# The first part of W_in, fetched through ScalarE's queue after x's first half, in a Mamba-2 and mixture-of-experts layer

## The chip, the cores and the metric
The kernel runs on one Trainium2 chip, on all eight cores, each with one of eight sequences and a copy of all weights. The cores exchange nothing. The metric is device microseconds of the slowest core; lower is better.

## The reference
Each core has x of 512 tokens by 256 and computes, in float32,

```python
x = x + layernorm(mamba2(layernorm(x)))
x = x + layernorm(moe(layernorm(x)))
```

`mamba2` is a projection, a causal convolution of four taps, a scan in chunks with four heads of 128 and a state of 64, a gate and a projection back:

```python
zxbcdt = u @ W_in                      # 256 x 1156: z 512, x 512, B and C 128, dt 4
z, xBC, dt = split(zxbcdt)
dt = softplus(dt + dt_bias)
x, B, C = split(silu(causal_dwconv(xBC, conv_w, conv_b)))
y = ssd(x * dt, -exp(A_log) * dt, B, C) + x * D
y = rmsnorm(y * silu(z)) * norm_w
return y @ W_out
```

`moe` has 16 routed experts of width 176, four of them chosen for each token, and a shared expert of width 704 with a gate of its own. Only the very first step matters here: layernorm(x) and its product with W_in.

## The kernel before, in words
Each engine has its own program, written out in order, and they meet through semaphores. A product of float32 matrices is made of three passes of TensorE: both sides are split into a high part (rounded by a copy) and a low part (what is left of the raw value), and high by high, high by low and low by high are added in PSUM (`three`, L1169 to L1173). So each weight has to be fetched, copied to its high part and subtracted to its low part before its product is complete.

W_in is fetched in four parts, W_IN_PARTS (L28): part 0 has the 132 last columns (B, C and dt; 528 bytes a row, 132 KB), parts 1 and 2 have 256 columns of x each (256 KB), part 3 has the 512 columns of z (512 KB). x (512 KB) is fetched in two halves of 256 tokens. All tiles have 128 partitions.

SP's program (L320 on) issues, without any wait: x's two halves (L325, x_loaded0 and x_loaded1), the four parts of W_in (L327, win_loaded0 to win_loaded3), W_out (L328, 512 KB), the gates' weights (L329, 18 KB, rows of 72 bytes) and the index (L330). Then it waits until GpSimd has made all four low parts (L340), and goes on with the weights of the experts. ScalarE issues one DMA, `small` (L509, 20.5 KB: convolution taps, biases and the like), as its first instruction.

The start on the other engines:
- VectorE: in_stats(0) (L770) waits for x's first half; L773 takes its statistics, L778 turns them into mean and variance. L787 and L789 centre and scale the first half (L789 waits for ScalarE's root), then the same for the second half with L773, L791 and L793. L784 (low_x) makes the low part of the transposed x from PSUM, for each half.
- ScalarE: after `small` it works on aneg (L512, L514). in_scale(0) (L525, L527) takes the root of the variance when mv0_done is there, L533 scales the odd quarter, L537 (high_x) copies the transposed half out of PSUM as its high part. The order is in_scale(0), scale_x_odd(0), high_x(0), in_scale(1), scale_x_odd(1), high_win(1), high_x(1), high_win(2). high_win(i) (L516 to L519) waits for win_loaded of part i and makes its high part. Then come the first step of the convolution (L551) and what follows.
- GpSimd: sets constants, then high_win_first (L393 to L396) waits for win_loaded0 and makes the high part of part 0, L404 makes the low part of each part, and after part 0 L412 and L413 put the dt columns together (wdt_both).
- TensorE: eight filling matmuls (L1185), whose result nobody reads, then two more when x's statistics are there and one after the root; turn_input(0) (L1180) transposes the first half of x; three more filling matmuls. Then it waits for win_hi_first (the high part of part 0) and for xt_hi of the first half. The short projections follow in this order: B and C of the first half with win_hi (L1217), the transposes of the second half (L1180), L1217 with win_lo (waits for win_lo_done) and with xt_lo, dt with wdt_both (L1222, waits for wdt_done), and the same for the second half, which needs xt_hi_done and xt_lo_done of that half. Right behind them comes the first long matmul: project(p_x[0]) with L1171 to L1173, 512 columns each, which needs win_lo of part 1. From there on TensorE works nearly without a gap to the end.

Of the kernel before, what the change touches and what calls it, by code (L numbers as in the profile page):

```python
# [14 lines left out]
P = 128  # L15
# [12 lines left out]
W_IN_PARTS = [slice(2 * D_INNER, W_IN_COLS), slice(D_INNER, 3 * D_INNER // 2), slice(3 * D_INNER // 2, 2 * D_INNER), slice(0, D_INNER)]  # L28
# [48 lines left out]
def raw_parts(c):  # L77

    every = slice(0, P)
    if c != SHARED_CHUNKS - 1:  # L80
        return [(every, every, w_cols(c))]
    filled, down_cols = slice(P - LAST_ROWS, P), slice(D_OFF, D_OFF + D_MODEL)
    return [(rows, filled, down_cols) for rows in (slice(0, P - LAST_ROWS), filled)] + [(every, every, slice(G_OFF, U_OFF))]
# [35 lines left out]
def sandwich_kernel(nc, x, w_in, w_out, small_d, gates_w, moe_w, ident_d, causal_d, later_d, index_d, out):  # L119
# [6 lines left out]
    def sem(name):  # L126
        if name not in sems:
            sems[name] = whole.enter_context(nc.semaphore(name))
        return sems[name]
# [8 lines left out]
    def alloc(name, shape, dt=F32):  # L138
        return whole.enter_context(nc.sbuf_tensor(name, shape, dt))
# [8 lines left out]
    def tokens(q):  # L148
        return slice(q * P, (q + 1) * P)
# [7 lines left out]
    def steps_of(i):  # L157
        return slice(i * PAIR, (i + 1) * PAIR)
# [5 lines left out]
    with whole:  # L164
# [18 lines left out]
        win_raw = alloc("win_raw", [P, KD, W_IN_COLS])  # L183
# [115 lines left out]
        def expert_rows(r):  # L299

            first = r * P // I_MOE
            cut = min((first + 1) * I_MOE - r * P, P)
            parts = [(slice(0, cut), first)]
            return parts + ([(slice(cut, P), first + 1)] if cut < P else [])
# [7 lines left out]
        def low_done(c):  # L312

            if c == DVE_LOW:
                return sem("w_lo_done_dve"), 1
            return sem("w_lo_done"), c + (c < DVE_LOW)

        with nc.Block() as block:
            @block.sync
            def _(sp):  # L320
                w_in_v = w_in.rearrange("(k p) n -> p k n", p=P)
                x_v = x.rearrange("(q p) d -> p q d", p=P)

                for i in range(2):
                    sp.dma_start(x_in[:, steps_of(i), :], x_v[:, steps_of(i), :]).then_inc(sem(f"x_loaded{i}"), 16)  # L325
                for i, cols in enumerate(W_IN_PARTS):
                    sp.dma_start(win_raw[:, :, cols], w_in_v[:, :, cols]).then_inc(sem(f"win_loaded{i}"), 16)  # L327
                sp.dma_start(w_o[:], w_out.rearrange("(h p) n -> p h n", p=P)).then_inc(sem("wo_loaded"), 16)  # L328
                sp.dma_start(rw_raw[:], gates_w.rearrange("(k p) e -> p k e", p=P)).then_inc(sem("rw_loaded"), 16)  # L329
                sp.dma_start(index[:], index_d).then_inc(sem("index_loaded"), 16)  # L330

                def load_raw(c):

                    if c >= RAW_SLOTS:
                        sp.wait_ge(*low_done(c - RAW_SLOTS))
                    for dst_rows, src_rows, cols in raw_parts(c):
                        sp.dma_start(raw[c % RAW_SLOTS][dst_rows, cols], moe_w[c, src_rows, cols]).then_inc(sem(f"raw_loaded{c % RAW_SLOTS}"), 16)

                sp.wait_ge(sem("win_lo_done"), len(W_IN_PARTS))  # L340
                for c in range(RAW_SLOTS):
                    load_raw(c)

                for c in range(RAW_SLOTS, W_SLOTS + RAW_SLOTS):
                    load_raw(c)
                sp.wait_ge(sem("comb_t_done"), 1)
                sp.dma_start(comb_dram, comb_t[:]).then_inc(sem("comb_stored"), 16)
                load_raw(W_SLOTS + RAW_SLOTS)
                sp.wait_ge(sem("comb_stored"), 16)

                def load_spread(r):
                    if r >= SPREAD_SLOTS:

                        sp.wait_ge(sem("weighted_done"), r - SPREAD_SLOTS + 1)
                    for rows, e in expert_rows(r):
                        sp.dma_start(spread[r % SPREAD_SLOTS][rows, :], comb_dram[e:e + 1, :].to_broadcast(
                            [rows.stop - rows.start, SEQ])).then_inc(sem(f"spread_loaded{r % SPREAD_SLOTS}"), 16)

                for r in range(1, ROUTED_CHUNKS):
                    load_spread(r)  # L360
                    if W_SLOTS + RAW_SLOTS + r < CHUNKS:
                        load_raw(W_SLOTS + RAW_SLOTS + r)
                for q in range(QS):
                    sp.wait_ge(sem("final_done"), q + 1)
                    sp.dma_start(out[tokens(q), :], final[:, q, :]).then_inc(sem("out_stored"), 16)
                sp.wait_ge(sem("out_stored"), 16 * QS)
# [141 lines left out]
            def _(act):  # L508
# [3 lines left out]
                nc.scalar.activation(aneg[:], alog_row, ACT.Exp).then_inc(sem("a_exp_done"), 1)  # L512
                act.wait_ge(sem("a_exp_done"), 1)
                nc.scalar.activation(aneg[:], aneg[:], ACT.Copy, scale=-1.0).then_inc(sem("dt_step"), 1)  # L514

                def high_win(i):  # L516
                    cols = W_IN_PARTS[i]
                    act.wait_ge(sem(f"win_loaded{i}"), 16)
                    nc.scalar.activation(win_hi[:, :, cols], win_raw[:, :, cols], ACT.Copy).then_inc(sem("win_hi_done"), 1)  # L519
# [1120 lines left out]
```

## Time and profile before

| | us |
|---|---|
| median of 3 runs | 174.97 |
| lowest and highest of them | 174.5, 175.99 |
| the profiled execution's own time | 175.79 |
| its span (slowest core, first to last instruction) | 174.0 |
| spans of the eight cores | 171.8 to 174.0 |

The profile is of one execution. Its own time is the span of its slowest core and 1.79 us around it. Times in rows are us from the start of that core's span. A row of a timeline has the start, the duration, the engine (a q behind it is its queue of issues), the line, the operation, what it writes and reads, how many are merged in the row, and in brackets how long the engine had been idle and what ended that. PE is TensorE, PEld its weight load, DVE VectorE, ACT ScalarE, POOL GpSimd, SP SyncE.

### The profile page before, as it was taken

The page shows a single profiled execution, that of the slowest core. Times are in us where ns is not written, and L with a number is a line of the kernel's source. Part 1 is how long each engine was busy: PE and PEld are TensorE (multiplying, and loading weights), DVE is VectorE, ACT ScalarE, POOL GpSimd, SP SyncE. Part 2 cuts the span into 40 slices and gives each one's busy share as a digit, 9 for nine tenths or more (in the row PEclk, how much of TensorE's full clock was granted, in tenths as well). Part 3 has the DMA queues.
Part 4 walks back from the last instruction along what each step waited for, and adds up shares of the span by engine and source line. Part 5 has one row for each costly group of instructions (what it writes and reads, how often), then busy time and mean ns, then how long its engine had stood idle before and what let it go on. Part 6 is the DMA issues. An engine that isn't in the chain of part 4 may idle for free.

```text
span 174.0 us, 2932 instructions; the slowest of 8 cores (171.8 to 174.0 us)
## 1 busy us (share of the span) xinstructions
PE 166.1 (95%) x1032; PEld 146.2 (84%) x1032; DVE 106.6 (61%) x239; ACT 94.7 (54%) x177; POOL 85.7 (49%) x84
## 2 busy tenths in 40 slices
PE   6699999999999999999999999999999999999990
PEld 5387887888999899988888888888888888889980
DVE  1747996867657579574776654444444555546584
ACT  3368999978933553675446544444444444443341
POOL 8442999986935400275464444444444444440032
PEclk9969999999999999999999999999999999999997
DMA  3970250002332420058847998656555686220003
GB/s 97 200 226 1 56 219 0 2 2 71 116 69 81 105 80 0 4 145 211 242 138 160 158 184 205 191 145 180 157 159 131 118 184 167 71 60 4 2 0 121
DMA packets 10783, 19.41 MB, mean 112 GB/s; under 512 B 1792, under 2 KB 4352, under 8 KB 10768
## 3 DMA queue, kind: packets, MB, share of 16 engines
q1 hardware_dynamic: 10624, 19.21, 42.2%
q8 instruction: 8, 0.13, 0.3%
q10 hardware_dynamic: 144, 0.02, 0.1%
q14 instruction: 7, 0.06, 0.1%
HBM read 18.66 MB, written 0.56 MB: 110 GB/s over the span
## 4 chain that ended last, share of the span: by engine, by line
PE 88%; DVE 3%; DMA 2%; POOL 2%; issue 2%; ACT 1%; POOLq 0%; DVEq 0%; ACTq 0%
PE bank L1171 16%; PE bank L1172 16%; PE bank L1173 16%; PE bank L1508 6%; PE bank L1509 6%; PE bank L1510 6%; PE bank L1373 4%; DMA x_in<-in_x 2%; PE bank L1333 2%; PE bank L1318 1%; PE bank L1311 1%; PE bank L1217 1%; POOL win_lo L451 1%; PE bank L1356 1%; PE bank L1180 1%
## 5 line engine op out<-in xcount | busy, mean ns | idle before, releaser
L451 POOL TENSOR_TENSOR w_lo<-win_raw,w_hi 128x768 fp32r<-128x768 f32 x15 | 27.8, 1852 | 34.7 <-ACT w_hi L619 33.4
L712 ACT ACTIVATE seg_hi<-bank 128x512 fp32r<-128x512 f32 (+2 forms) x36 | 18.1, 503 | 48.5 <-DVE bank L1077 48.5
L451 POOL TENSOR_TENSOR win_lo<-win_raw,win_hi 128x768 fp32r<-128x768 f32 (+1 forms) x12 | 21.7, 1805 | 23.3 <-ACT win_hi L619 22.6
L1090 DVE TENSOR_TENSOR seg_lo<-bank,seg_hi 128x512 fp32r<-128x512 f32 (+1 forms) x34 | 19.7, 581 | 17.2 <-ACT seg_hi L712 16.9
L1074 DVE TENSOR_TENSOR weighted<-bank,spread 128x512 f32<-128x512 f32 (+1 forms) x24 | 15.5, 647 | 22.0 <-ACT bank L702 21.3
L1171 PE MATMUL bank<-xt_hi,win_hi 128*128 128x512 f32 (+1 forms) x78 | 27.9, 357 | 0.1
L1172 PE MATMUL bank<-xt_lo,win_hi 128*128 128x512 f32 (+1 forms) x78 | 27.5, 353 | 0.0
L1173 PE MATMUL bank<-xt_hi,win_lo 128*128 128x512 f32 (+1 forms) x78 | 27.5, 353 | 0.0
L1171 PE MATMUL bank<-xt_hi,w_hi 128*128 128x512 f32 (+1 forms) x72 | 25.7, 357 | 0.0
L1172 PE MATMUL bank<-xt_lo,w_hi 128*128 128x512 f32 (+1 forms) x72 | 25.2, 350 | 0.0
L1173 PE MATMUL bank<-xt_hi,w_lo 128*128 128x512 f32 (+1 forms) x72 | 25.2, 349 | 0.0
L1077 DVE TENSOR_TENSOR bank<-weighted,bank 128x512 f32<-128x512 f32 (+2 forms) x36 | 20.8, 577 | 5.9 <-ACT weighted L700 3.4
L702 ACT ACTIVATE bank<-bank 128x512 f32<-128x512 f32 (+1 forms) x24 | 13.1, 548 | 11.9 <-PE bank L1173 11.9
L1508 PE MATMUL bank<-w_hi,seg_hi 128*128 128x256 f32 x60 | 16.8, 280 | 0.0
L1510 PE MATMUL bank<-w_hi,seg_lo 128*128 128x256 f32 x60 | 16.8, 280 | 0.0
L1509 PE MATMUL bank<-w_lo,seg_hi 128*128 128x256 f32 x60 | 16.7, 279 | 0.0
L1171 PEld LDWEIGHTS bank<-xt_hi,win_hi 128*128 128x128 f32 x78 | 14.6, 188 | 2.2 <-DVE seg_lo L1090 0.3
L1173 PEld LDWEIGHTS bank<-xt_hi,win_lo 128*128 128x128 f32 x78 | 14.6, 188 | 2.2
L1172 PEld LDWEIGHTS bank<-xt_lo,win_hi 128*128 128x128 f32 x78 | 14.7, 188 | 1.7
L1173 PEld LDWEIGHTS bank<-xt_hi,w_lo 128*128 128x128 f32 x72 | 13.6, 188 | 1.8
L1171 PEld LDWEIGHTS bank<-xt_hi,w_hi 128*128 128x128 f32 x72 | 13.6, 188 | 1.6
L1172 PEld LDWEIGHTS bank<-xt_lo,w_hi 128*128 128x128 f32 x72 | 13.6, 188 | 1.5
(228 smaller groups left out, 358.4 us busy)
## 6 DMA issues: line engine op xcount, KB each, us to landing
win_raw<-in_moe SPq DMA_DIRECT2D x27, 384.0 KB, 3.5
spread<-comb_scratch SPq DMA_DIRECT2D x7, 256.0 KB, 4.2
spread<-comb_scratch SPq DMA_DIRECT2D x4, 224.0 KB, 4.1
spread<-comb_scratch SPq DMA_DIRECT2D x4, 192.0 KB, 4.4
spread<-comb_scratch SPq DMA_DIRECT2D x4, 160.0 KB, 4.5
x_in<-in_x SPq DMA_DIRECT2D x2, 256.0 KB, 4.3
win_raw<-in_W_in SPq DMA_DIRECT2D x2, 256.0 KB, 7.1
win_raw<-in_W_in SPq DMA_DIRECT2D x1, 512.0 KB, 8.6
```

What stands on the lines that cost most here:

```text
L451: nc.gpsimd.tensor_tensor(w_lo[slot_of(c)][:, w_cols(c)], raw[c % RAW_SLOTS][:, w_cols(c)], f32(w_hi[slot_of(c)][:, w_cols(c)]), ALU.subtr ...
L702: nc.scalar.activation(p_g[b][:, cols], p_g[b][:, cols], ACT.Silu).then_inc(sem("silu_g_done"), 1)
L712: nc.scalar.activation(h_hi[h_slot(s)][rows, cols], hidden_bank(s)[rows, cols], ACT.Copy).then_inc(sem("h_hi_done"), 1)
L1074: nc.vector.tensor_tensor(weighted[b][:, cols], p_g[b][:, cols], spread[r % SPREAD_SLOTS][:, cols], ALU.mult).then_inc(sem("weighted_done" ...
L1077: nc.vector.tensor_tensor(hidden_bank(s)[rows, cols], weighted[b][rows, cols], hidden_bank(s)[rows, cols], ALU.mult).then_inc(sem("hidden_ ...
L1090: nc.vector.tensor_tensor(dst, hidden_bank(s)[rows, cols], f32(h_hi[h_slot(s)][rows, cols]), ALU.subtract).then_inc(sem("h_lo_done"), 1)
L1171: nc.tensor.matmul(dst, lh, rh, start=start, stop=False)
L1172: nc.tensor.matmul(dst, lh, rl, start=False, stop=False)
L1173: return nc.tensor.matmul(dst, ll, rh, start=False, stop=stop)
L1508: nc.tensor.matmul(dst, hh[:, tokens(q)], hi, start=(s == (0, EARLY)[q // PAIR] and q % PAIR == 0), stop=False, skip_group_check=True)
L1509: nc.tensor.matmul(dst, hh[:, tokens(q)], lo, start=False, stop=False, skip_group_check=True)
L1510: last = nc.tensor.matmul(dst, hl[:, tokens(q)], hi, start=False, stop=(s in (EARLY - 1, FIRST_ROUTED - 1, LAST_HALVES[q // PAIR][1])), sk ...
```

## The change
SP no longer issues part 0 of W_in; its loop starts at part 1. ScalarE issues part 0, behind its two operations on aneg and a wait until x's first half has landed, and ahead of in_scale(0). The semaphore of part 0 and all that waits for it stay as they are. The view w_in_v moves out of SP's program, so that both can use it.

```diff
--- before.py
+++ after.py
@@ -315,15 +315,15 @@
                 return sem("w_lo_done_dve"), 1
             return sem("w_lo_done"), c + (c < DVE_LOW)
 
+        w_in_v = w_in.rearrange("(k p) n -> p k n", p=P)
         with nc.Block() as block:
             @block.sync
             def _(sp):
-                w_in_v = w_in.rearrange("(k p) n -> p k n", p=P)
                 x_v = x.rearrange("(q p) d -> p q d", p=P)
 
                 for i in range(2):
                     sp.dma_start(x_in[:, steps_of(i), :], x_v[:, steps_of(i), :]).then_inc(sem(f"x_loaded{i}"), 16)
-                for i, cols in enumerate(W_IN_PARTS):
+                for i, cols in enumerate(W_IN_PARTS[1:], 1):
                     sp.dma_start(win_raw[:, :, cols], w_in_v[:, :, cols]).then_inc(sem(f"win_loaded{i}"), 16)
                 sp.dma_start(w_o[:], w_out.rearrange("(h p) n -> p h n", p=P)).then_inc(sem("wo_loaded"), 16)
                 sp.dma_start(rw_raw[:], gates_w.rearrange("(k p) e -> p k e", p=P)).then_inc(sem("rw_loaded"), 16)
@@ -512,6 +512,8 @@
                 nc.scalar.activation(aneg[:], alog_row, ACT.Exp).then_inc(sem("a_exp_done"), 1)
                 act.wait_ge(sem("a_exp_done"), 1)
                 nc.scalar.activation(aneg[:], aneg[:], ACT.Copy, scale=-1.0).then_inc(sem("dt_step"), 1)
+                act.wait_ge(sem("x_loaded0"), 16)
+                act.dma_start(win_raw[:, :, W_IN_PARTS[0]], w_in_v[:, :, W_IN_PARTS[0]]).then_inc(sem("win_loaded0"), 16)
 
                 def high_win(i):
                     cols = W_IN_PARTS[i]
```

## Rows read from the trace of the kernel before

**Rows 1.** Spans and mean granted clock of three of the eight cores
```profile
core 0: 174.0 us, clock 0.985
core 1: 172.2 us, clock 0.995
...
core 4: 173.0 us, clock 0.996
```

**Rows 2.** The page: the chain that ended last, shares of the span by engine
```profile
PE 88%; DVE 3%; DMA 2%; POOL 2%; issue 2%; ACT 1%; POOLq 0%; DVEq 0%; ACTq 0%
```

**Rows 3.** Timeline of core 0, the slowest, up to the first long matmul
```profile
0.79 0.42 ACTq L509 DMA_DIRECT2D small<-in_small  x1
...
4.29 0.21 ACT L512 ACTIVATE aneg<-small 128x4 f32<-128x4 f32 x1 [1.76 <-DMA small<-in_small]
...
4.63 2.33 SPq L329 DMA_DIRECT2D rw_raw<-in_gates  x1
4.81 0.75 DVE L773 BATCH_NORM_STATS2 st<-x_in 128x6 f32<-128x256 f32 x2 [3.35 <-DMA x_in<-in_x]
...
6.06 0.29 ACT L525 ACTIVATE log_v<-mv,eps 128x2 f32<-128x2 f32 x1 [1.33 <-DVE mv L778]
6.22 0.40 POOL L396 CAST win_hi<-win_raw 128x264 fp32r<-128x264 f32 x1 [1.54 <-DMA win_raw<-in_W_in]
...
6.63 0.98 DVE L789 TENSOR_SCALAR x_norm<-x_in,mv,rs 128x256 f32<-128x256 f32 x1 [0.28 <-ACT rs L527]
...
6.71 0.75 POOL L404 TENSOR_TENSOR win_lo<-win_raw,win_hi 128x264 fp32r<-128x264 f32 x1
...
9.94 1.11 PE L1180 MATMUL bank<-ident,x_norm 128*128 128x128 f32 x4
...
13.36 0.39 PE L1171 MATMUL bank<-xt_hi,win_hi 128*128 128x512 f32 x1
```

**Rows 4.** Timeline of core 1, the same stretch
```profile
1.80 2.00 SPq L327 DMA_DIRECT2D win_raw<-in_W_in  x4
...
3.22 0.20 ACT L512 ACTIVATE aneg<-small 128x4 f32<-128x4 f32 x1 [0.69 <-DMA small<-in_small]
...
3.94 0.75 DVE L773 BATCH_NORM_STATS2 st<-x_in 128x6 f32<-128x256 f32 x2 [2.48 <-DMA x_in<-in_x]
...
7.41 0.46 POOL L396 CAST win_hi<-win_raw 128x264 fp32r<-128x264 f32 x1 [2.75 <-DMA win_raw<-in_W_in]
...
7.96 0.75 POOL L404 TENSOR_TENSOR win_lo<-win_raw,win_hi 128x264 fp32r<-128x264 f32 x1
...
8.21 0.65 DVE L793 TENSOR_SCALAR x_norm<-x_in,mv,rs 128x256 f32<-128x256 f32 x1 [0.59 <-ACT rs L527]
...
8.91 0.66 PE L1180 MATMUL bank<-ident,x_norm 128*128 128x128 f32 x4 [0.47 <-DVE x_norm L793]
...
11.55 0.40 PE L1171 MATMUL bank<-xt_hi,win_hi 128*128 128x512 f32 x1
```

**Rows 5.** Timeline of core 4, the same stretch
```profile
4.29 0.75 DVE L773 BATCH_NORM_STATS2 st<-x_in 128x6 f32<-128x256 f32 x2 [2.83 <-DMA x_in<-in_x]
...
7.34 0.40 POOL L396 CAST win_hi<-win_raw 128x264 fp32r<-128x264 f32 x1 [2.67 <-DMA win_raw<-in_W_in]
...
8.37 0.41 DVE L793 TENSOR_SCALAR x_norm<-x_in,mv,rs 128x256 f32<-128x256 f32 x1 [0.42 <-ACT rs L527]
...
10.00 0.63 ACT L519 ACTIVATE win_hi<-win_raw 128x512 fp32r<-128x512 f32 x1 [1.12 <-DMA win_raw<-in_W_in]
...
12.46 0.40 PE L1171 MATMUL bank<-xt_hi,win_hi 128*128 128x512 f32 x1
```

**Rows 6.** Windows of core 0: length, engines' busy us, PEclk, DMA share, GB/s
```profile
4.90:8.35 3.45, 2.12 (x9) 1.12 (x9) 2.91 (x8) 1.01 (x3) 1.48 (x4) 1.00 0.92 178
8.35:11.76 3.41, 3.41 (x15) 2.74 (x14) 1.66 (x6) 2.68 (x7) 1.19 (x1) 0.50 0.91 271
```

**Rows 7.** Windows of core 1, from 4 to 6 us, same columns
```profile
4.00:6.00 2.00, 2.00 (x7) 1.33 (x5) 1.54 (x6) 0.75 (x3) 0.60 (x3) 1.00 0.85 95
```

## The prediction
> **What bounds the kernel now.** I read the spans of the cores first, then the chain that ended last in the slowest core, then the timelines of three cores up to the first long matmul (L1171). The spans differ, and the time is that of the slowest, core 0 with 174.0 us; core 1 needs 172.2 and core 4 173.0 [rows 1]. 88% of the chain lies on TensorE, in one long row of work [rows 2]. So what counts of the start is when that row begins. The first L1171 matmul starts at 13.36, 11.55 and 12.46 us in cores 0, 1 and 4 [rows 3 to 5]. Subtracted from the span it leaves 160.64, 160.65 and 160.54 us [rows 1, 3 to 5]. Behind that matmul the three are equal to 0.11 us; they differ in the first 11 to 13 us alone. Outside the span lie 175.79 - 174.00 = 1.79 us. So the time is (first L1171 of the latest core) + 160.64 + 1.79.
>
> What sets that start? Call x0 the moment when x's first half has landed (VectorE starts L773), and T the moment when part 0 of W_in has (GpSimd starts L396). Core 0: x0 4.81, T 6.22. Core 1: 3.94 and 7.41. Core 4: 4.29 and 7.34 [rows 3 to 5]. T - x0 is thus 1.41, 3.47 and 3.05 us. From x0 to the first L1171 pass 8.55, 7.61 and 8.17 us. Three things make these differ.
> First, GpSimd's L404 (0.75 us, the low half of part 0) delays VectorE's scaling of x where the two meet. In core 0 it meets L789, which takes 0.98 us and ends 0.15 us after L404; in core 1 it meets L793, which takes 0.65 us and again ends 0.15 us after it. In core 4, where it comes later, L793 takes 0.41 us [rows 3 to 5]. L789 has the same shape, so core 0 loses 0.57 us there.
> Second, in core 4 ScalarE waited 1.12 us for part 1 (L519). L519 stands ahead of high_x(1) in ScalarE's program, so the second half of x waited too. From L793 to L1171 core 4 takes 4.09 us; core 1 takes 3.34, of which 0.24 are L793's delay: 0.99 us lost [rows 4, 5].
> Third, core 0's granted clock was 0.50 (1.2 GHz) from 8.35 to 11.76 us, after a stretch at 1.00 in which TensorE was busy for 2.12 of 3.45 us [rows 6]. From the second transposes (L1180) to L1171 it took 3.42 us, core 1 took 2.64 [rows 3, 4]: 0.78 us.
>
> **The change part by part.** SP issues one DMA less. Its four L327 take 2.00 us, 0.50 each [rows 4], so parts 1 to 3, W_out, the gates and the index are issued 0.5 us earlier. x's two DMAs stay ahead of them all: x0 doesn't move in my sum.
>
> ScalarE gets a wait for x_loaded0 and one issue. The wait ends at x0; the statistics for which ScalarE waits next are there 1.25 us later (L773 at 4.81, L525 at 6.06) [rows 3]. ScalarE's only issue in the trace, L509, takes 0.42 us, an L327 takes 0.50 [rows 3, 4]: I take 0.5, which lies in the gap of 1.25 us at no cost. Behind the waiting instruction stand in_scale, scale_x_odd, high_x and all else of ScalarE. They need x's first half anyway; only an issue of over 1.2 us holds them, and then every microsecond of it is on the path. The two operations on aneg stand ahead of the wait; the first starts at 4.29, 0.52 us ahead of x0 [rows 3].
>
> Landing of part 0. The trace has no such transfer; the nearest is `small` (20.5 KB, ScalarE's queue, beside SP's x), issued at 0.79 and used at 4.29 in core 0 and 3.22 in core 1: 3.5 and 2.4 us [rows 3, 4]. I start from 2.5, nearer to core 1, since part 0 is issued when x's first half is through. It has 132 KB, 111 more; at half of the 271 GB/s that core 0 moves under full load [rows 6] that adds 0.82 us. I take 3.35 us from x0. The low end is 2.4 (`small` at its best), the high end 5.6 (part 0 on SP's queue now, from 1.80 to 7.41, core 1) [rows 4].
>
> T is then 8.16, 7.29 and 7.64 us in cores 0, 1 and 4: cores 0 and 4 get part 0 later than now, core 1 earlier. L404 starts 0.5 us after T and ends at T + 1.25. L793, whose own moment is x0 + 4.1 to 4.3 (4.08 in core 4, 4.27 in core 1), ends 0.15 us behind it, at T + 1.4; the second transposes start 0.05 us later, and L1171 2.64 us after these at full clock [rows 4, 5]. So L1171 starts at T + 4.1, that is x0 + 7.45.
> Core 0: L789 is free of L404 (0.57 us back); L404 runs from 8.65 to 9.40, and the second transposes start at 9.60 (now 9.94). With the clock at 1.00 L1171 starts at 12.24, with 0.50 as now at 13.02. I take 12.24: the first transposes and the three filling matmuls behind them come 0.57 us earlier, so TensorE has more to do ahead of 8.35.
> Core 1: 11.4 (now 11.55).
> Core 4: 7.64 + 4.1 = 11.75 without a wait for part 1. Part 1 is now directly behind x, with 132 KB less ahead of it (0.49 us at 271 GB/s) [rows 6], so about half of the 0.99 us stays: 12.25 (now 12.46).
> The latest is core 0 or 4 at 12.25: 12.25 + 160.64 + 1.79 = 174.7 us, 1.1 below the profiled execution's 175.79. The median of the runs shown is 174.97, by the same sum a latest L1171 at 12.54: those runs had less of core 0's mishaps, and against them 0.3 us is left. Nothing further on is moved: GpSimd waits for part 0 as before, and SP's next DMAs stand behind win_lo_done.
>
> The DMA engines as a resource: in core 1 they were busy for 0.85 of the time from 4 to 6 us and moved only 95 GB/s, just when part 0 was next in turn [rows 7]. Either those rows of 528 bytes are slow wherever they run, or any transfer of that moment is held, and then part 0 can't land much before 7.3 in core 1. I count neither; they bound the gain or loss here to -0.3 and +0.5 us.
>
> **The rivals.**
> A: ScalarE's issue doesn't go through in 0.5 us. For it: SP's L329, an issue of 18 KB, took 2.33 us in core 0, from 4.63 to 6.96, and x0 + 0.05 lies inside [rows 3]. If what holds SP holds ScalarE too, in_scale waits with it. Against it: L509 took no more than 0.42 us at 0.79, when SP was issuing x, and SP's queue has one DMA less in it. Price: SP comes to L329 0.5 us earlier, so I let the hold end at 6.46; part 0 lands 3.3 us later, L1171 starts 4.1 us after it, at 13.86: 176.3 us; held to 6.96 it is 176.8. It decides from an issue of 1.2 us, and is the case on the slower side.
> B: part 0 lands late because it takes turns with 1.5 MB of SP's transfers. For it: those are all queued by then, and the DMA engines stay busy for 0.91 of the time to 11.76 us [rows 6]. Against it: `small` passed beside 512 KB of x. Price: at 4.5 us from x0, T is 9.3 in core 0 and L1171 starts at 13.4: 175.8 us. It decides once T - x0 is over 3.8.
> C: nothing changes that counts. Core 0's clock falls again (13.02: 175.45 us), or x0 and part 1 set the latest core as in the runs shown: 175.0 us. For it: the edit leaves x0, the part of the start that differs most, where it is.
> D: the wait for part 1 goes wholly and no core has a mishap: core 4 at 11.75, core 0 no later, 174.2 us.
>
> **How the numbers follow.** Forecast (174.7, its own range 174.2 to 175.2): 0.45. C: 0.28. A: 0.12. B: 0.10. D: 0.05. About 1% (1.75 us) is what a measurement of this kernel can tell from no change. Slower by that is over 176.7, the upper part of A: 0.05. Faster by it is under 173.2, a latest L1171 at 10.8, earlier than in any of the three cores: 0.02. The rest, 0.93, is within 1%. The range goes from a little under D, 173.9, to A's 176.3.
>
> **What would show it.** Right: ScalarE's issue at x0 with some 0.5 us, and L525 still 1.25 us after x0; T - x0 near 3.35 in every core in place of 1.4 to 3.5; L789 at 0.41 us everywhere; L793 ending 0.15 us behind L404; the first L1171 at about x0 + 7.45; span minus that still 160.6. Wrong: L525 over 1.3 us after x0 (A), T - x0 over 3.8 (B), an x0 that moves. If the latest core still has its first L1171 at 12.5 or later, C holds.

## The result, and the profile after

| | us |
|---|---|
| median before, in the same comparison | 174.92 |
| median after | 181.65 (181.42 to 181.77, 6 runs) |
| ratio, with its 95% interval | 1.037 (1.035 to 1.040) |
| forecast, and its range | 174.7, 173.9 to 176.3 |

The change costs 6.7 us. The forecast was 7 us too low, and the result lies outside its range. In some executions the cores of one die ran at a lower granted clock and took longer; those are left out of every time given here. Spans and clocks of four cores after it:

```profile
core 0: 178.4 us, clock 0.986
core 1: 179.5 us, clock 0.981
core 2: 180.0 us, clock 0.981
...
core 4: 179.3 us, clock 0.978
```

In [rows 1] core 0 was alone with 174.0; now all are late, and the mean clock of cores 1 and 4 is lower as well. The page's chain that ended last, by engine and by line (of the second line only the head matters):

```profile
PE 85%; DMA 7%; POOL 2%; DVE 2%; issue 1%; POOLq 0%; ACT 0%; DVEq 0%
PE bank L1173 16%; PE bank L1174 15%; PE bank L1175 15%; PE bank L1510 6%; PE bank L1511 6%; PE bank L1512 6%; DMA win_raw<-in_W_in 5%; PE bank L1375 4%; PE bank L1335 2%; DMA x_in<-in_x 2%; PE bank L1219 2%; PE bank L1320 2%; PE bank L1313 1%; POOL win_lo L451 1%; PE bank L1358 1%
```

TensorE's share fell from 88% [rows 2] to 85%, and DMA's rose from 2% to 7%: 5% of 180 us is one transfer of W_in. The timeline of core 1 shows it; these lines stand against [rows 4]. Lines from 516 on have moved down by two (L773 is L775, L1171 is L1173, and so on).

```profile
3.33 0.47 SPq L328 DMA_DIRECT2D w_o<-in_W_out  x1
3.61 0.39 ACTq L516 DMA_DIRECT2D win_raw<-in_W_in  x1
3.61 0.75 DVE L775 BATCH_NORM_STATS2 st<-x_in 128x6 f32<-128x256 f32 x2 [2.15 <-DMA x_in<-in_x]
...
4.86 0.30 ACT L527 ACTIVATE log_v<-mv,eps 128x2 f32<-128x2 f32 x1 [1.63 <-DVE mv L780]
...
5.43 0.41 DVE L791 TENSOR_SCALAR x_norm<-x_in,mv,rs 128x256 f32<-128x256 f32 x1 [0.28 <-ACT rs L529]
...
7.95 0.41 DVE L795 TENSOR_SCALAR x_norm<-x_in,mv,rs 128x256 f32<-128x256 f32 x1 [0.21 <-ACT rs L529]
...
12.92 0.40 POOL L396 CAST win_hi<-win_raw 128x264 fp32r<-128x264 f32 x1 [8.26 <-DMA win_raw<-in_W_in]
...
13.38 0.79 PE L1219 MATMUL bank<-xt_hi,win_hi 128*128 128x256 f32 x2 [5.90 <-POOL win_hi L396]
...
13.97 1.06 PE L1182 MATMUL bank<-ident,x_norm 128*128 128x128 f32 x4
...
18.66 0.63 PE L1173 MATMUL bank<-xt_hi,win_hi 128*128 128x512 f32 x1
```

Read it from the top. x0 is 3.61 us. ScalarE's issue starts there and takes 0.39 us; L527 comes 1.25 us after x0, as before. Nothing holds ScalarE. Core 0 shows it best, where ScalarE issued part 0 in the middle of a long issue of SP:

```profile
4.09 2.70 SPq L329 DMA_DIRECT2D rw_raw<-in_gates  x1
5.11 0.39 ACTq L516 DMA_DIRECT2D win_raw<-in_W_in  x1
```

In core 1, VectorE's two scalings take 0.41 us each, undisturbed. And then GpSimd waits for part 0 until 12.92 us: 9.31 us after x0, where 3.35 was forecast. Since TensorE's program has the projection with part 0 ahead of the second transposes, the second half of x, ready at 8.36, stands still until 13.97. The first long matmul starts at 18.66, 7.11 us later than in [rows 4]. The remainder of the span is 179.5 - 18.66 = 160.84 us, against 160.65 before. The slowest core is core 2:

```profile
13.38 0.40 POOL L396 CAST win_hi<-win_raw 128x264 fp32r<-128x264 f32 x1 [8.72 <-DMA win_raw<-in_W_in]
...
19.12 0.61 PE L1173 MATMUL bank<-xt_hi,win_hi 128*128 128x512 f32 x1
```

19.12 us there, 160.88 us to the end of its span, and 181.71 - 180.0 = 1.71 us around it. So the model of the time (latest first long matmul, plus 160.6 to 161.1, plus 1.7 to 1.8) held in all eight cores; the start moved.

Windows of core 1 (length, busy us of TensorE, its weight load, VectorE, ScalarE, GpSimd, then PEclk, DMA share, GB/s):

```profile
4.00:6.00 2.00, 2.00 (x7) 1.50 (x6) 1.38 (x6) 1.01 (x3) 0.60 (x3) 1.00 0.94 119
8.00:11.00 3.00, 0.00 (x0) 0.00 (x0) 0.96 (x2) 0.98 (x2) 0.00 (x0) 1.00 0.94 266
11.00:14.00 3.00, 0.62 (x3) 0.63 (x4) 0.00 (x0) 0.00 (x0) 0.99 (x2) 0.79 0.39 110
14.00:18.66 4.66, 4.66 (x23) 3.99 (x23) 0.69 (x1) 1.30 (x3) 2.99 (x5) 0.50 0.00 0
```

From 8 to 11 us no compute engine has more than 1 us of work and the DMA engines move 266 GB/s: the core waits for memory. TensorE did nothing from 8 to 11 us and 0.62 us from 11 to 14; the clock fell in that second stretch (0.79 in the mean) and was 0.50 (1.2 GHz) for the whole of 14.00 to 18.66. The DMA issues by line say whose bytes those were (KB each, us from issue to landing):

```profile
win_raw<-in_W_in SPq DMA_DIRECT2D x2, 256.0 KB, 6.9
win_raw<-in_W_in SPq DMA_DIRECT2D x1, 512.0 KB, 8.6
w_o<-in_W_out SPq DMA_DIRECT2D x1, 512.0 KB, 9.8
win_raw<-in_W_in ACTq DMA_DIRECT2D x1, 132.0 KB, 9.3
```

W_out, issued at 3.33, took 9.8 us, to about 13.1; part 0, issued at 3.61, took 9.3, to 12.9. A transfer of 132 KB landed together with the last of the 1.5 MB that SP had issued ahead of it.

The packets of the two queues tell when part 0 moved at all. q1 is SP's queue and q10 ScalarE's; the columns are packets, MB and the share of 16 engines. First core 1 from 4 to 8.5 us, then from 9 to 12.5:

```profile
q1 hardware_dynamic: 653, 0.73, 89.8%
```

```profile
q1 hardware_dynamic: 939, 0.75, 70.8%
q10 hardware_dynamic: 270, 0.13, 15.2%
```

Up to 8.5 us, 4.9 us after its issue, not one packet of part 0 had moved. From 9 us on its packets ran beside those of SP's queue, which moved 0.75 MB in the same time, W_out among them. So part 0 waited while most of W_in's other parts passed, and then shared the engines with the rest.

### The profile page after: what moved, and what is told of

Its sections match the earlier page's. It is cut to its first block, busy times and chain, and to the rows that moved or that the text cites. A ratio compares the mean times of both kernels' runs of the same rounds, so it can differ in the third digit from the quotient of the medians.

```text
span 180.0 us, 2932 instructions; the slowest of 8 cores (178.3 to 180.0 us)
## 1 busy us (share of the span) xinstructions
PE 167.0 (93%) x1032; PEld 147.7 (82%) x1032; DVE 106.3 (59%) x239; ACT 94.7 (53%) x177; POOL 85.6 (48%) x84
## 3 DMA queue, kind: packets, MB, share of 16 engines
HBM read 18.66 MB, written 0.56 MB: 107 GB/s over the span
## 4 chain that ended last, share of the span: by engine, by line
PE 85%; DMA 7%; POOL 2%; DVE 2%; issue 1%; POOLq 0%; ACT 0%; DVEq 0%
PE bank L1173 16%; PE bank L1174 15%; PE bank L1175 15%; PE bank L1510 6%; PE bank L1511 6%; PE bank L1512 6%; DMA win_raw<-in_W_in 5%; PE bank L1375 4%; PE bank L1335 2%; DMA x_in<-in_x 2%; PE bank L1219 2%; PE bank L1320 2%; PE bank L1313 1%; POOL win_lo L451 1%; PE bank L1358 1%
## 5 line engine op out<-in xcount | busy, mean ns | idle before, releaser
L1173 PE MATMUL bank<-xt_hi,win_hi 128*128 128x512 f32 (+1 forms) x78 | 28.1, 360 | 0.1
L1173 PE MATMUL bank<-xt_hi,w_hi 128*128 128x512 f32 (+1 forms) x72 | 25.7, 357 | 0.0
L704 ACT ACTIVATE bank<-bank 128x512 f32<-128x512 f32 (+1 forms) x24 | 13.1, 548 | 11.9 <-PE bank L1175 11.9
L1173 PEld LDWEIGHTS bank<-xt_hi,win_hi 128*128 128x128 f32 x78 | 14.8, 190 | 2.2 <-DVE seg_lo L1092 0.3
L1173 PEld LDWEIGHTS bank<-xt_hi,w_hi 128*128 128x128 f32 x72 | 13.6, 188 | 1.6
```

What stands on the lines that cost most here:

```text
L704: nc.scalar.activation(p_g[b][:, cols], p_g[b][:, cols], ACT.Silu).then_inc(sem("silu_g_done"), 1)
L1173: nc.tensor.matmul(dst, lh, rh, start=start, stop=False)
```

## The experiments

Two theories stood at first. O: the DMA engines take transfers in the order of their issue, whichever queue they came through. Q: ScalarE's queue is served only when SP's has run down. Runs 1, 7 and 8 are edits of the kernel before, all others of the changed kernel. T is again the moment when GpSimd starts L396, that is, when part 0 has landed.

**Run 1: the same place, on SP's queue.**

```diff
-                for i, cols in enumerate(W_IN_PARTS):
+                for i, cols in enumerate(W_IN_PARTS[1:], 1):
                     sp.dma_start(win_raw[:, :, cols], ...)
                 sp.dma_start(w_o[:], ...)
+                sp.dma_start(win_raw[:, :, W_IN_PARTS[0]], ...).then_inc(sem("win_loaded0"), 16)
```

> Part 0 is issued by SP again, but behind W_out, with no wait. Theory O (the DMA engines take transfers in the order of their issue, whichever queue they came through): part 0 has the same 1.5 MB ahead of it as in the changed kernel, so it is used at 12 to 13.4 us and the time is 181 to 182 us, as there. Theory Q (ScalarE's queue is served only when SP's has run down): the same lateness would need ScalarE's queue; on SP's own queue part 0 should be no later than its bytes make it, 1.5 MB at 270 GB/s behind x, about 11 us, and the time 179 to 180. If the wait or ScalarE's issue costs something of its own, this kernel is faster than the changed one by that.

181.45 us, ratio 1.039 (1.034 to 1.044). Core 1's timeline:

```profile
3.33 0.47 SPq L328 DMA_DIRECT2D w_o<-in_W_out  x1
...
3.83 0.94 SPq L329 DMA_DIRECT2D win_raw<-in_W_in  x1
...
12.90 0.40 POOL L397 CAST win_hi<-win_raw 128x264 fp32r<-128x264 f32 x1 [8.24 <-DMA win_raw<-in_W_in]
...
17.83 0.39 PE L1172 MATMUL bank<-xt_hi,win_hi 128*128 128x512 f32 x1
```

T is 12.90, against 12.92 in core 1 of the changed kernel, and over the eight cores 12.59 to 13.49 against 12.06 to 13.38. No ScalarE, no wait for x, and the same loss: a place behind SP's 1.5 MB is enough for all of it. Theory O's numbers held; theory Q's (11 us, 179 to 180) didn't.

**Run 2: ScalarE's queue, but at the start.** Part 0 is issued by ScalarE right behind `small`, with no wait.

```diff
+                act.dma_start(win_raw[:, :, W_IN_PARTS[0]], ...).then_inc(sem("win_loaded0"), 16)
                 nc.scalar.preload_act_table_set("natural_log_exp_and_others")
...
-                act.wait_ge(sem("x_loaded0"), 16)
-                act.dma_start(win_raw[:, :, W_IN_PARTS[0]], ...).then_inc(sem("win_loaded0"), 16)
```

> Part 0 is issued by ScalarE, behind small and without a wait for x. Theory O: at about 1.2 us only x is ahead of it, so it is used at 7.4 us or earlier in every core and the time is 174.3 to 175.5 us. Theory Q: it still stands behind what SP issues afterwards, is used after 11 us, and the time is 180 or more.

T is 4.99 to 6.77 us, so theory Q fell: on the same queue the transfer lands over 6 us earlier if nothing was issued ahead of it but x. The time is 175.41 us, 1.005 of before (1.002 to 1.008): not better. Its slowest core shows one reason:

```profile
1.24 0.46 ACTq L510 DMA_DIRECT2D win_raw<-in_W_in  x1
...
5.09 0.75 DVE L774 BATCH_NORM_STATS2 st<-x_in 128x6 f32<-128x256 f32 x2 [3.64 <-DMA x_in<-in_x]
...
6.52 0.40 POOL L396 CAST win_hi<-win_raw 128x264 fp32r<-128x264 f32 x1 [1.86 <-DMA win_raw<-in_W_in]
...
6.91 1.00 DVE L790 TENSOR_SCALAR x_norm<-x_in,mv,rs 128x256 f32<-128x256 f32 x1 [0.28 <-ACT rs L528]
...
7.01 0.75 POOL L404 TENSOR_TENSOR win_lo<-win_raw,win_hi 128x264 fp32r<-128x264 f32 x1
```

L790, one line down from L789, takes 1.00 us in place of 0.41 and ends 0.15 us after L404, as in core 0 before [rows 3]; in two other cores it took 0.97 and 0.61. And as in that core, the clock was low behind it (0.54 in the mean from 8 to 11.5 us). x0 was 5.09 here, the latest of the profile; whether part 0 among x's transfers made it so, this one profile can't say.

**Run 3: the clock.** The changed kernel with 28 filling matmuls ahead of the wait for part 0.

```diff
-WARM_UP, MORE, AT_ROOT, FILL = 8, 2, 1, 3
+WARM_UP, MORE, AT_ROOT, FILL = 8, 2, 1, 28
```

> The changed kernel with 28 filling matmuls ahead of the wait for part 0 in place of 3. Clock theory: part 0 is used as late as in the changed kernel (12 to 13.4 us), but the clock stays at 1.00, the stretch from there to L1171 shrinks from 5.2 to 5.7 us to 3.7 to 4.2, and the time falls by 1.3 to 1.7 us to about 180.1. Rival (that stretch is long because the second half's work piles up behind part 0): it stays at 5.2 us or more and the time at 181.6.

179.46 us, 2.2 less than the changed kernel. Core 0, first its timeline, then its windows:

```profile
6.43 6.62 PE L1187 MATMUL bank<-seg_hi 128*128 128x512 f32 x28
...
12.55 0.40 POOL L396 CAST win_hi<-win_raw 128x264 fp32r<-128x264 f32 x1 [7.89 <-DMA win_raw<-in_W_in]
...
16.04 0.39 PE L1173 MATMUL bank<-xt_hi,win_hi 128*128 128x512 f32 x1
```

```profile
11.00:14.00 3.00, 3.00 (x17) 2.22 (x16) 0.00 (x0) 0.00 (x1) 1.30 (x4) 1.00 0.25 66
14.00:17.00 3.00, 3.00 (x23) 2.61 (x24) 0.87 (x2) 2.11 (x4) 2.67 (x4) 1.00 0.00 0
```

TensorE was busy all the time and kept 1.00. From T to the first long matmul took 3.49 us, where the changed kernel's cores took 4.65 to 5.74. In this core the fillers ended at 13.05, in time; where they ran on past T (core 1: to 14.32, T 12.41) the stretch took up to 4.57. Over the eight cores it fell from 5.38 us in the mean to 3.96 (expected: 3.7 to 4.2), so at least 1.4 us are the clock's; the rival, in which the piled-up work keeps the stretch at 5.2 us or more, fell. T happened to be 0.3 us earlier in the mean too (12.48 against 12.79), and 0.5 in the latest core, and so the time fell by more than the 1.3 to 1.7 us expected. The 1.4 us don't simply add to the 5.6 by which part 0 came later: in the kernel before, the same stretch took 4.67 us in the mean, with other waits in it, so it grew by only 0.7, and the first long matmul came 6.3 us later in the mean.

**Runs 4, 5 and 6: how many bytes are ahead.** The changed kernel, where SP waits until part 0 has landed, ahead of part 3 (run 4), of W_out (run 5) or of part 2 (run 6). Run 4:

```diff
                 for i, cols in enumerate(W_IN_PARTS[1:], 1):
+                    if i == 3:
+                        sp.wait_ge(sem("win_loaded0"), 16)
                     sp.dma_start(win_raw[:, :, cols], ...)
```

> The changed kernel, but SP waits for part 0 to land before it issues part 3 and what follows; parts 1 and 2 (512 KB) stay ahead of part 0. Theory O: 512 KB at 270 GB/s are 1.9 us behind x's end near 5.5, so part 0 is used at 8 to 8.7 us, L1171 starts at 12 to 13, and the time is 175 to 176 us. Theory Q says the same here. If instead the wait for x by itself makes part 0 late, it is used after 10 us.

Run 5:

```diff
+                sp.wait_ge(sem("win_loaded0"), 16)
                 sp.dma_start(w_o[:], ...)
```

> The changed kernel, but SP issues W_out and what follows only when part 0 has landed: parts 1 to 3 (1 MB) are ahead of part 0. Theory O: T lies between the 8.1 to 8.8 us with 512 KB ahead and the 12.1 to 13.4 with 1.5 MB, at 10.3 to 11 us, and the time between 175 and 181.6, near 178. Rival (part 0 only has to get in ahead of W_out): T at 8.8 or less and the time under 176.

Run 6:

```diff
+                    if i == 2:
+                        sp.wait_ge(sem("win_loaded0"), 16)
```

> The changed kernel, but SP issues only part 1 ahead and waits for part 0 to land before parts 2, 3 and the rest. Theory O: 256 KB ahead, T at 7.3 to 8 us, later than x0 + 3.3 in no core by much; L789 at 0.41 us everywhere, L1171 at 11.3 to 12, the time 174.0 to 174.8, no worse than the kernel before. If holding SP costs more (part 2 late for the third head, due by 15 us), the time is 175.5 or more.

Run 5 needs 179.23 us, ratio 1.026 (1.021 to 1.030). Its core 1:

Part 0 came in the 10.3 to 11 us expected, within 0.05; the time was expected near 178.

```profile
4.13 0.39 ACTq L517 DMA_DIRECT2D win_raw<-in_W_in  x1
...
10.98 0.37 SPq L329 DMA_DIRECT2D w_o<-in_W_out  x1
11.02 0.40 POOL L397 CAST win_hi<-win_raw 128x264 fp32r<-128x264 f32 x1 [6.36 <-DMA win_raw<-in_W_in]
```

Run 4 is read from cores 4 to 7 of its profile alone, and has no median: T 8.12 to 8.81 (expected 8 to 8.7), spans 172.7 to 173.4. Run 6 has two executions to go by, 175.41 and 176.34 us, too few for a ratio. The 174.0 to 174.8 expected were missed: T was 7.33 to 8.21, as expected but for one core, and yet it is no faster than before. Its core 1:

```profile
4.06 0.39 ACTq L518 DMA_DIRECT2D win_raw<-in_W_in  x1
...
7.51 0.48 POOL L398 CAST win_hi<-win_raw 128x264 fp32r<-128x264 f32 x1 [2.85 <-DMA win_raw<-in_W_in]
```

Holding the other parts back has its own price. In its slowest core, core 0, TensorE had to wait for a low part that came late, and the rest of the span behind the first long matmul took 162.01 us in place of 160.5 to 161.1:

```profile
18.57 0.50 PE L1175 MATMUL bank<-xt_hi,win_hi 128*128 128x512 f32 x1 [0.63 <-POOL win_lo L406]
```

**Run 7: the wait alone.** The kernel before, with the wait on SP ahead of all four parts.

```diff
+                sp.wait_ge(sem("x_loaded0"), 16)
                 for i, cols in enumerate(W_IN_PARTS):
```

> The kernel before with the wait for x's first half moved to SP, ahead of all four parts. The wait alone: part 0 starts at x0 in both this and the changed kernel, but nothing is ahead of it here but x's second half. T - x0 is 3.0 to 3.6 us and the time 174.3 to 175.5. Rival (the wait is what costs): T - x0 over 5 and the time over 177.

```profile
4.01 1.90 SPq L328 DMA_DIRECT2D win_raw<-in_W_in  x4
4.02 0.75 DVE L774 BATCH_NORM_STATS2 st<-x_in 128x6 f32<-128x256 f32 x2 [2.56 <-DMA x_in<-in_x]
...
7.74 0.40 POOL L397 CAST win_hi<-win_raw 128x264 fp32r<-128x264 f32 x1 [3.08 <-DMA win_raw<-in_W_in]
```

T - x0 is 3.72 here and 2.51 to 3.83 over the cores, 3.16 in the mean (3.0 to 3.6 were expected, and five cores lie outside); the time is 174.90 us, ratio 1.000 (0.997 to 1.003). Waiting for x shows no cost. An estimate of 3.35 us from x0 was fair for a transfer with nothing ahead of it but the second half of x.

**Run 8: part 0 behind part 1, all on SP.**

```diff
-                for i, cols in enumerate(W_IN_PARTS):
+                for i, cols in sorted(enumerate(W_IN_PARTS), key=lambda part: (1, 0, 2, 3)[part[0]]):
```

> The kernel before with part 0 issued behind part 1 in SP's own queue, no wait. Theory O: T is later than before by 256 KB, about 1 us: 7.8 to 8.6 us in place of 6.2 to 7.6. T - x0 then passes 3.8, so L1171 starts at T + 3.5, 11.4 to 12.2; no core loses L789's 0.57 us. Time 174.2 to 175.0, the same as before or 0.3 less.

T 8.16 to 8.88 (7.8 to 8.6 were expected), 175.11 us, ratio 1.002 (1.000 to 1.004). No difference that can be told. T is 8.54 in the mean, where run 6, with the same 256 KB ahead, had 7.63. In run 6 nothing was issued right behind part 0, here 1.25 MB were. That what comes behind a transfer can cost it time is not shown by this pair alone, as the queue differs too; run 9 tests it directly.

**Run 9: is it the order alone?** The changed kernel; ScalarE raises a semaphore behind its issue, and SP waits for that, and for no landing, ahead of W_out.

```diff
+                sp.wait_ge(sem("part0_issued"), 1)
                 sp.dma_start(w_o[:], ...)
...
                 act.dma_start(win_raw[:, :, W_IN_PARTS[0]], ...).then_inc(sem("win_loaded0"), 16)
+                act.sem_inc(sem("part0_issued"), 1)
```

> The changed kernel, but SP issues W_out as soon as ScalarE has issued part 0, not 0.4 us ahead of it, and waits for no landing. Nothing else differs; both are in flight together in either kernel. Theory O (order of issue): part 0 has only parts 1 to 3 ahead, so T is 10.6 to 11.1 us as in the run that held W_out back altogether, and the time 179 to 179.5. Rival R (the two queues share the engines by turns, whichever was issued first, and W_out costs part 0 its half): T is 11.8 us or more, close to the changed kernel's 12.1 to 13.4, and the time 180.5 to 181.7.

180.56 us, ratio 1.034 (1.028 to 1.041). Core 1:

```profile
3.73 0.39 ACTq L517 DMA_DIRECT2D win_raw<-in_W_in  x1
...
4.19 0.37 SPq L329 DMA_DIRECT2D w_o<-in_W_out  x1
...
12.16 0.40 POOL L397 CAST win_hi<-win_raw 128x264 fp32r<-128x264 f32 x1 [7.50 <-DMA win_raw<-in_W_in]
```

Theory O missed in T, in all eight cores, and in the time. Rival R, by which the queues share the engines whichever transfer was issued first, came nearer: its time held, at the low end (180.5 to 181.7), and so did its T (11.8 us or more) in six cores of eight. T is 11.24 to 12.53, between the 10.58 to 11.05 of run 5 and the changed kernel's 12.06 to 13.38. Part 0 was issued 0.46 us ahead of W_out, and W_out still cost it 1.2 us in the mean (12.11 against 10.90). So the order of issue is not a strict rule, and the packets of the changed kernel, above, say the same: part 0 ran beside the end of SP's queue, though all of it had been issued first. What holds for all runs is that part 0 came later, through either queue, the more SP had issued ahead of it. What kept its packets back for the first 4.9 us in core 1, and what decides when they join in, no run here shows.

All runs in one table, T in us over the cores of one profile each. The medians of the kernel before beside them were 174.4 to 175.1:

| | KB ahead, behind x | T, mean | T | latest first long matmul | median us |
|---|---|---|---|---|---|
| run 2 | 0, amid x | 6.10 | 4.99 to 6.77 | 13.64 | 175.41 |
| run 7 | 0 | 7.07 | 6.33 to 7.75 | 11.72 | 174.90 |
| before | 0 | 7.19 | 6.22 to 7.64 | 13.36 | 174.92 |
| run 6 | 256 | 7.63 | 7.33 to 8.21 | 12.41 | 175.41, 176.34 |
| run 8 | 256 | 8.54 | 8.16 to 8.88 | 12.38 | 175.11 |
| run 4, cores 4 to 7 | 512 | 8.53 | 8.12 to 8.81 | 12.30 | none |
| run 5 | 1024 | 10.90 | 10.58 to 11.05 | 16.80 | 179.23 |
| run 9 | 1024, W_out beside | 12.11 | 11.24 to 12.53 | 18.11 | 180.56 |
| after | 1536 | 12.79 | 12.06 to 13.38 | 19.12 | 181.65 |
| run 1 | 1536 | 12.95 | 12.59 to 13.49 | 19.23 | 181.45 |

Between 512 and 1536 KB each 512 KB costs 2.4 and 1.9 us, 221 and 277 GB/s; core 0 moved 271 GB/s under full load [rows 6]. Added to the 7.19 us of before at 271 GB/s, the bytes ahead give T to within 0.6 us in every row but run 2, amid x, and run 9 (11.06 by this sum, 12.11 measured). They are what counts most; what is issued beside or right behind counts too.

## Why the prediction was wrong, point by point

- What bounds the kernel. Right, and it carried over: in every profile (of run 4, in cores 4 to 7) the first long matmul plus 160.5 to 161.3 us gave the span, but for two cores of run 6 with up to 162.0.
- ScalarE's wait and issue at no cost. Right: 0.39 us in core 1, and L527 1.25 us after x0 in all cores. Rival A fell with it. In core 0 SP's issue lasted from 4.09 to 6.79 us, and ScalarE's, at 5.11, took 0.39 us inside it; in no core did it take longer than 0.44.
- x0 stays. It was 3.52 to 5.11 us against 3.63 to 4.81, no shift that one profile can tell.
- L404's collision with L789 goes. Right in all eight cores. It was worth 0.57 us in the one core that had it, and L793 too ran undisturbed in all, since part 0 came after all of it. So the forecast that L793 ends 0.15 us behind L404 missed: it was over long before.
- The landing of part 0. This is the step that failed: "I take 3.35 us from x0". It measured 7.79 to 9.63. The sum priced a transfer's latency and a half share of the bandwidth, as if ScalarE's queue had a lane of its own; `small`, from which it was taken, was issued at the same moment as x and had nothing ahead of it. Part 0 was issued when 1.5 MB had been. Those bytes over 271 GB/s are 5.8 us, and 5.8 us added to the 7.19 us at which part 0 landed before, in the mean of eight cores, are 13.0: the measured mean is 12.79. The sum could have been made at the time: the prediction had the 271 GB/s, the 1.5 MB (in rival B) and T in three cores, 6.99 us in their mean. Rival B named the cause, turns with SP's 1.5 MB. It too was priced far too low, at 4.5 us from x0 and without a working, and it had a chance of 0.10 on the argument that `small` had passed beside x.
- "The high end 5.6" failed too. It was drawn from part 0 on SP's queue with only x ahead, and so bounded nothing about a transfer behind 1.5 MB. An upper bound from the rows was there: W_out, last of the large ones, landed when all had.
- The clock. The prediction hoped for fewer drops, from more to do ahead of 8.35 us. With part 0 late it went the other way: TensorE had no work for 5.90 us in core 1, and the clock was 0.50 when work came. Rule "L1171 starts at T + 4.1" gave 17.0 for core 1; 18.66 came. Run 3 shows most of the difference as the clock's.
- C and D, and the bound on the rows of 528 bytes. From 4 to 6 us core 1 moved 119 GB/s with a DMA share of 0.94 when no packet of part 0 was moving; in [rows 7] it was 95. So that dip belongs to the moment and not to part 0's short rows.

A rule of the Trainium skill bears on the step that failed: in DMA: Bandwidth & Descriptors, section Queues, rings and completion order, each DMA engine takes turns between the queues for which it has work, a packet at a time. By it part 0, alone in its queue, would have been through after a few turns, which is the 3.35 us of the forecast. The trace agrees only in part. From 9 us on the packets of both queues did run side by side, 270 of ScalarE's and 939 of SP's up to 12.5 us in core 1, and run 9's 1.2 us are what W_out costs in such sharing. But no turn came in the first 4.9 us, and it is there that the 3.35 us were lost: by the runs, the bytes issued ahead counted and the queue did not.

## What to carry to other kernels

A second issuing queue was no way past a backlog here. Before a DMA is moved later, add up the bytes already issued by all engines at that moment and divide by the rate at which the core fetches. Two things brought the transfer in earlier: issuing it early (run 2) and holding the others back until it has landed (runs 4 to 6), and the second has a price of its own (run 6). Where TensorE waits for a small transfer, keep it ahead of everything that is needed later: here 132 KB came 5.6 us later, and of the stretch behind it 1.4 us were the clock's, which had fallen while TensorE stood idle.

## What the runs showed of the hardware that was not expected

- ScalarE's queue brought no earlier landing against transfers that SP had issued before. No packet of part 0 moved for 4.9 us after its issue in core 1, then they ran beside SP's. T was 12.92 through ScalarE's queue and 12.90 through SP's, in the same core and place.
- In core 1 TensorE was without work for 5.90 us and then ran at 0.50 from 14.00 to 18.66 us; with fillers it kept 1.00, and the stretch took 1.4 us less in the mean.
- An issue of ScalarE (0.39 us) went through in the middle of one of SP that took 2.70 us.
- From 4 to 6 us the DMA engines of core 1 moved 95 GB/s before and 119 GB/s after, at a share of 0.85 and 0.94, though part 0 was moving in the first case and not in the second. No run looked into the cause.
